# A decoder layer: bias sums, two evictions, a cast and the first moves put on other engines, under a new order

### Which function is being tuned?

```python
q = split_heads(x @ Wq + bq)
k = split_heads(x @ Wk + bk)
v = split_heads(x @ Wv + bv)
att = jnp.einsum('bhqd,bhkd->bhqk', q, k) * scale
att = jnp.where(mask, att, -jnp.inf)       # causal
att = jax.nn.softmax(att, axis=-1)
y = jnp.einsum('bhqk,bhkd->bhqd', att, v)
x = layernorm(x + y @ Wo + bo)             # then the cross-attention, then:
x = layernorm(x + bitlinear(silu(bitlinear(x, w_gate)) * bitlinear(x, w_up), w_down))
```

### What was edited?

- The sums of |bk| and |bq| (b_sum) come from two ScalarE activations with accumulation, in place of two VectorE reductions, and the matmul that adds them to the bound runs first, in place of last.
- Pieces 1 and 3 of b = 0 are evicted by VectorE, in place of ScalarE; pieces 0, 2 and 4 to 7 stay on ScalarE.
- For the first group of heads (g = 0), the moves of pieces 0 and 1 are halved: SyncE issues those of side 0 and GpSimd those of side 1. Before, GpSimd issued piece 0's and SyncE piece 1's.
- Both parts of pieces 4 to 7 of b = 0 are made by GpSimd; before, the high part was ScalarE's and the low part VectorE's.
- ORDER is another string: 1981 units in place of 1984, since there are 56 stirs in place of 59. Its other units are the same, in another order.

```diff
--- before.py
+++ after.py
@@ -43,50 +43,50 @@
 LAST_ORDER = [(0, 0), (0, 1), (1, 0), (0, 2), (0, 3), (1, 1), (1, 2), (1, 3)]
 
 
-STIRS = 59
+STIRS = 56
 WARM_UP = 36
 PARTS, LAST_PARTS = [(0, 4), (4, 4)], [(0, 4), (4, 2), (6, 2)]
 
 ORDER = (
-    "rr6r0sr1sgr2sr3sr6r1wr0ggfgm23m01m45r6m01m23m45r6m01m23r4m01fffm56m23m01a45a23w6aa01w4a23am56m01om23m45w6ssa"
...
+    "rr6r0r1ssr2r3ssr6gwggfffffr0r6gm23m01m45r6m01m23m45r6m01m23r4m01m56fm23m01a45a23m45w6w0aa23ssa45om23aa45ffa0"
...
 )
 
 
@@ -134,6 +134,8 @@
 
     def first_mover(g, n):
         return "pool" if n % 2 == BY_POOL else ("sp", "act")[g % 2]
+
+    shared = ((0, 0), (0, 1))
 
     assert P % D == 0 and T == 2 * BANK and 2 * TK == P and SH < HALF and C == 2 * P and F == 2 * BANK
 
@@ -256,7 +258,7 @@
 
     first = ranges(0)
     for n in range(NP):
-        first += [Unit("kq", 0, n, "act")]
+        first += [Unit("kq", 0, n, "dve" if n in (1, 3) else "act")]
         first += [Unit("v", 0, t, "dve") for t in tiles(n - SLOTS + 1)[::2]] if n in (SLOTS - 1, SLOTS) else []
     chains = {"a": [], "o": [], "m": [], "r": first, "s": [Unit("split", 0, n) for n in range(NP)], "p": [], "w": crossing() + context(0) + weights(),
               "g": [Unit("move", 0, i) for i in moves],
@@ -356,7 +358,7 @@
         off_pick = sb("off_pick", [TK + H, H, TK], BF16)
         headmask, oddmask = sb("headmask", [P, HC]), sb("oddmask", [P, 2])
         half_c = sb("half_c", [P, TH])
-        first_out = sb("first_out", [P, 1])
+        first_out = sb("first_out", [P, 1 + 2 * CC])
         round_c, unround_c = sb("round_c", [P, 1]), sb("unround_c", [P, 1])
         wsum, wmean, wscale = sb("wsum", [P, 3]), sb("wmean", [P, 3]), sb("wscale", [P, 3])
         wdq = sb("wdq", [P, 3])
@@ -484,6 +486,7 @@
         pool_ready, consts_ready, masks_ready, ones_moved = (
             sem(n) for n in ("pool_ready", "consts_ready", "masks_ready", "ones_moved"))
         tops_ready, scale_ready, unscale_ready, mask_ready = (sem(n) for n in ("tops_ready", "scale_ready", "unscale_ready", "mask_ready"))
+        sums_ready = sem("sums_ready")
         wsum_ready, wscale_ready = sem("wsum_ready"), sem("wscale_ready")
         tern_rounded, tern_ready, tern_cast = sem("tern_rounded"), sem("tern_ready"), sem("tern_cast")
         ctx_loaded, biased = sem("ctx_loaded"), sem("biased")
@@ -513,7 +516,11 @@
         def wait_moved(engine, b, g, n):
 
             by_sp = first_mover(g, n) == "sp"
-            if b == 0 and not by_sp:
+            if (g, n) in shared:
+                if b == 0:
+                    engine.wait_ge(first_moved[g][n], MOVED // 2)
+                engine.wait_ge(moved[g][n], MOVED * b + MOVED // 2)
+            elif b == 0 and not by_sp:
                 engine.wait_ge(first_moved[g][n], MOVED)
             else:
                 engine.wait_ge(moved[g][n], MOVED * (b + by_sp))
@@ -541,12 +548,12 @@
             first = (g // GE * QC + h) * 2
             return [first, first + 1]
 
-        def move_piece(engine, b, g, n, done):
+        def move_piece(engine, b, g, n, done, sides=(0, 1)):
 
             t, _, h = pieces[n]
             heads = slice(g * HG // 2, (g + 1) * HG // 2)
             for j, i in enumerate((K_PART, Q_PART)[t]):
-                for s in range(2):
+                for s in sides:
                     at, first = slice(s * HALF + j * D, s * HALF + (j + 1) * D), (g % GE * 2 + s) * P // (2 * GE)
                     dst = (k_stack[at, b % 2, heads, h * BANK:(h + 1) * BANK], q_stack[at, b % 2, h, heads, :])[t]
                     engine.dma_start(dst, pieces_sb[n % SLOTS][first:first + P // (2 * GE), i, :]).then_inc(done[g][n % SLOTS], 16)
@@ -557,9 +564,9 @@
                 if b > 1:
 
                     sp.wait_ge(scores_ready, 2 * ((b - 2) * NS + after[b - 2][1, g]))
-                for n in [n for n in pieces_of(g, h) if b > 0 or first_mover(g, n) == "sp"]:
+                for n in [n for n in pieces_of(g, h) if b > 0 or first_mover(g, n) == "sp" or (g, n) in shared]:
                     sp.wait_ge(low_ready, b * NP + n + 1)
-                    move_piece(sp, b, g, n, moved)
+                    move_piece(sp, b, g, n, moved, (0,) if b == 0 and (g, n) in shared else (0, 1))
 
             def load_shift(b, c, g):
                 m = shift_of[b, c, g]
@@ -689,8 +696,8 @@
                     slot_left(pool, b, 0, n % SLOTS)
                 else:
                     slot_left(pool, b - 1, CC - 1, n % SLOTS)
-                if (b, n) == (1, 0):
-                    pool.wait_ge(low_ready, NP)
+                if (b, n) == (0, SLOTS):
+                    pool.wait_ge(low_ready, SLOTS)
                 pool.wait_ge(act_taken, find["kq", b, n].taken)
                 pool.tensor_copy(dst[:, 0, :], src).then_inc(high_ready, 1)
                 pool.wait_ge(high_ready, m + 1)
@@ -699,9 +706,9 @@
             for u in order:
                 if u.kind == "move" and u.b == 0:
                     g, h = u.idx
-                    for n in [n for n in pieces_of(g, h) if first_mover(g, n) == "pool"]:
+                    for n in [n for n in pieces_of(g, h) if first_mover(g, n) == "pool" or (g, n) in shared]:
                         pool.wait_ge(low_ready, n + 1)
-                        move_piece(pool, u.b, g, n, first_moved)
+                        move_piece(pool, u.b, g, n, first_moved, (1,) if (g, n) in shared else (0, 1))
                     if (g, h) == (1, 1):
                         make_masks()
                         pool.drain()
@@ -720,7 +727,7 @@
                     pool.wait_ge(res_loaded[u.idx], 16 * (u.b + 1))
                     for t in tiles(u.idx):
                         pool.tensor_tensor(xt[:, t, :], xt[:, t, :], bo_b[:], ALU.add).then_inc(biased, 1)
-                if u.kind == "split" and u.b > 0:
+                if u.kind == "split" and (u.b > 0 or u.idx >= SLOTS):
                     split(u.b, u.idx)
                 if u.kind == "qcast":
                     e, r = u.idx
@@ -862,10 +869,11 @@
                         for n in begun:
                             project(find["kq", 0, n], [0])
                         pe.wait_ge(consts_ready, 1)
+                        pe.wait_ge(sums_ready, 2)
+                    pe.matmul(ps[:, k, 0:2], ones[:], b_sum[:], start=True, stop=False)
                     pe.wait_ge(tops_ready, b + 1)
                     for d in range(CC):
-                        pe.matmul(ps[:, k, 0:2], ones[:], v_top[:, d, :], start=(d == 0), stop=False)
-                    mm = pe.matmul(ps[:, k, 0:2], ones[:], b_sum[:], start=False, stop=True)
+                        mm = pe.matmul(ps[:, k, 0:2], ones[:], v_top[:, d, :], start=False, stop=(d == CC - 1))
                 elif kind == "v":
                     if b == 0 and u.idx == 0:
                         pe.wait_ge(v_loaded, 32)
@@ -1166,7 +1174,10 @@
             act.dma_start(bk_c[:], bk).then_inc(bias_loaded[1], 16)
             act.dma_start(bq_c[:], bq).then_inc(bias_loaded[0], 16)
             act.wait_ge(pool_ready, 5)
-            act.activation(first_out[:], round_c[:], ACT.Identity, bias=round_c[:, 0:1])
+            act.activation(first_out[:, 0:1], round_c[:], ACT.Identity, bias=round_c[:, 0:1])
+            for t, bias in enumerate((bk_c, bq_c)):
+                act.wait_ge(bias_loaded[1 - t], 16)
+                act.activation(first_out[:, 1 + CC * t:1 + CC * (t + 1)], bias[:], ACT.Abs, accum_out=b_sum[:, t:t + 1]).then_inc(sums_ready, 1)
             o_turns = [u for u in order if u.kind == "turn"]
             for u in order:
                 if u.kind == "scores":
@@ -1187,12 +1198,10 @@
                         act.wait_ge(consts_ready, 1)
                         act.wait_ge(low_ready, n + 1)
                         move_piece(act, u.b, g, n, first_moved)
-                if u.kind == "split" and u.b == 0:
+                if u.kind == "split" and u.b == 0 and u.idx < SLOTS:
                     n = u.idx
-                    if n >= SLOTS:
-
-                        slot_left(act, 0, 0, n % SLOTS)
-                    act.wait_ge(act_taken, find["kq", 0, n].taken)
+                    taken = find["kq", 0, n]
+                    act.wait_ge(act_taken if taken.taker == "act" else dve_taken, taken.taken)
                     act.activation(pieces_sb[n % SLOTS][:, 0, :], full[:, n % 2, :], ACT.Copy).then_inc(high_ready, 1)
                 if u.kind == "abs":
                     n = u.idx
@@ -1248,7 +1257,14 @@
             def take(u):
                 kind, k, b, R = u.kind, u.bank, u.b, room_of(u)
                 dve.wait_ge(unit_ready, u.ready)
-                if kind == "bound":
+                if kind == "kq":
+                    n = u.idx
+                    side, e, h = pieces[n]
+                    dve.wait_ge(scale_ready, 1)
+                    if n >= 2:
+                        dve.wait_ge(low_ready, n - 1)
```

(45 more changed lines are left out.)

### What did one profiled run look like?

The page is one execution under the profiler, slowest core; times in us unless marked ns, Lnnn a source line. Parts: engine busy times, 40 slices in busy tenths (PEclk is TensorE's granted clock), DMA queues, the critical chain, the costliest instruction groups (busy, mean ns, idle before and its releaser), DMA issues.

```text
span 837.2 us, 20734 instructions
## 1 busy us (share of the span) xinstructions
PE 785.0 (94%) x7712; PEld 387.7 (46%) x7738; DVE 687.3 (82%) x1261; ACT 575.8 (69%) x752; POOL 345.0 (41%) x582
## 2 busy tenths in 40 slices
PE   8799999999999999999999999999999998999996
PEld 6444355354553434534454343543545443445644
DVE  5999998768998799877999689884899848836698
ACT  3267965458866588655885679856697579864595
POOL 5742345314542345422544234454424404452344
PEclk9899999999999999999999999999999999999999
DMA  6542002200211000110130011020010000010001
GB/s 179 144 112 73 11 20 65 71 20 14 52 52 46 20 21 2 39 59 17 30 84 27 12 28 46 2 80 10 21 27 27 20 2 26 3 51 2 2 1 52
DMA packets 37188, 32.88 MB, mean 39 GB/s; under 512 B 9828, under 2 KB 33252, under 8 KB 37092
## 3 DMA queue, kind: packets, MB, share of 16 engines
q1 hardware_dynamic: 33844, 28.93, 12.3%
q0 software_dynamic: 1536, 1.58, 0.8%
q10 hardware_dynamic: 1712, 1.05, 0.5%
HBM read 14.55 MB, written 4.19 MB: 22 GB/s over the span
## 4 chain that ended last, share of the span: by engine, by line
PE 58%; DVE 26%; ACT 5%; issue 5%; POOL 3%; DMA 1%; SPq 1%; POOLq 0%; DVEq 0%; ACTq 0%
DVE shift L1410 12%; PE ps L1055 10%; PE ps L837 8%; PE ps L1040 6%; PE ps L1018 6%; PE ps L850 4%; PE ps L916 3%; PE ps L989 2%; PE ps L1001 2%; PE ps L801 2%; PE ps L946 2%; PE ps L958 2%; POOL xt L776 2%; DVE stats L1319 2%; PE ps L826 2%
## 5 line engine op out<-in xcount | busy, mean ns | idle before, releaser
L1410 DVE TENSOR_REDUCE shift<-ps 128x2 f32<-128x1024 f32 (+2 forms) x320 | 343.8, 1112 | 38.4 <-PE ps L1018 21.1
L1161 ACT ACTIVATE probs<-ps 128x1024 f32<-128x1024 f32 (+3 forms) x384 | 294.1, 811 | 113.0 <-PE ps L1040 110.3
L1055 PE MATMUL ps<-probs,v_aug 128*32 128x512 f32 (+3 forms) x1536 | 158.4, 500 | 0.3 <-ACT probs L1161 0.3
L716 POOL TENSOR_SCALAR_AFFINE_SELECT probs<-probs 128x512 f32<-128x512 f32 x128 | 81.4, 645 | 154.5 <-ACT probs L1161 153.7
L1018 PE MATMUL ps<-k_stack,q_stack 48*128 48x512 f16 (+3 forms) x768 | 115.6, 330 | 12.3 <-DVE shift L1410 6.3
L1040 PE MATMUL ps<-q_stack,k_stack 49*128 49x512 f16 (+3 forms) x768 | 115.0, 329 | 11.6 <-DVE shift L1410 4.2
L1040 PEld LDWEIGHTS ps<-q_stack,k_stack 49*128 49x128 f16 x768 | 37.8, 93 | 107.6 <-ACT probs L1161 35.5
L1018 PEld LDWEIGHTS ps<-k_stack,q_stack 48*128 48x128 f16 x768 | 41.3, 94 | 98.0 <-DVE shift L1410 34.5
L1102 ACT ACTIVATE full<-ps,bias_scaled,kq_scale 128x512 f32<-128x512 f32 x32 | 24.9, 779 | 42.2 <-PE ps L850 28.5
L1024 PE MATMUL ps<-causal,pick_h 64*128 64x64 bf16 x1024 | 53.2, 190 | 0.0
L1024 PEld LDWEIGHTS ps<-causal,pick_h 64*128 64x128 bf16 x1024 | 46.8, 96 | 13.2 <-issue 0.5
(11 more groups left out here) (238 smaller groups left out, 1371.2 us busy)
## 6 DMA issues: line engine op xcount, KB each, us to landing
q_stack<-part_sb SPq DMA_DIRECT2D x168, 32.0 KB, 2.0
k_stack<-part_sb SPq DMA_DIRECT2D x144, 32.0 KB, 2.0
xT<-in_x_cols SPq DMA_DIRECT2D x8, 512.0 KB, 4.8
xt<-in_x SPq DMA_DIRECT2D x8, 512.0 KB, 4.0
out_x<-xt SPq DMA_DIRECT2D x7, 512.0 KB, 3.0
q_stack<-shiftT SPq DMA_DIRECT2D x128, 1.0 KB
k_stack<-part_sb POOLq DMA_DIRECT2D x48, 32.0 KB, 2.0
region<-in_w_gate SPq DMA_DIRECT2D x4, 256.0 KB, 3.2
```

Of the source, the lines that this page charges most:

```text
L716: pool.affine_select(out=blk, in_=blk, compare_op=ALU.is_ge, fill=0.0, base=0, pattern=[[0, HG], [1, P]], channel_multiplier=-1).then_inc( ...
L1055: mm = pe.matmul(ps[DV * i:DV * (i + 1), SUM_BANK, off:BANK], v_aug[:, kb, at:at + DV], probs_of(b, n)[:, i, :], start=first, stop=last)
L1161: act.activation(probs_of(b, n)[:, 2 * p:2 * p + 2, :], pair(u)[:, :, 0:BANK - off], ACT.Exp, scale=exp_scale).then_inc(probs_ready, 1)
L1410: dve.tensor_reduce(to[:, :, pairs[0]:pairs[-1] + 1, qb % TH], pair(u)[:, :, 0:len(pairs) * w].rearrange("p j (h w) -> p j h w", w=w), AX. ...
```

### How long did it take before?

| | before |
|---|---|
| time, median of 3 | 839.31 us (838.5 to 842.38) |
| profiled execution, time | 839.25 us |
| its span | 837.2 us |
| PE busy | 785.0 us (94%), 7712 matmuls |
| DVE busy | 687.3 us (82%) |
| ACT busy | 575.8 us (69%) |
| POOL busy | 345.0 us (41%) |
| mean granted TensorE clock | 0.992 |
| stirs (PE, pick_h 128 x 256) | 236 matmuls, 32.6 us, 274 ns each |
| chain that ended last, by engine | PE 58%, DVE 26%, ACT 5%, issue 5%, POOL 3% |

### What happened to the run time?

New time over old: 0.997, so close to no change.

The kernel after the change takes 836.48 us (median of 22 executions, 833.68 to 839.42), the kernel before 838.72 (median of 22). The ratio is 0.997, with a 95% interval of 0.9961 to 0.9978: 2.2 us less, 0.3%.

What follows compares the result with a forecast made beforehand. The prediction took VectorE's chain as the bound up to the first score matmul, then a full VectorE, and TensorE from 100 us on. Its terms, 1.9 + 1.4 = 3.3 us, gave 836.0 us, range 830.5 to 841.0.

Steps and rivals of the forecast that it cites:

- Bias sums off VectorE's chain, 0.4 us: Before the first score matmul: two bias sums of 0.16 us leave VectorE's chain, worth about 0.4 us with their gaps.
- A step of 1.0 us from one low part to the next in place of 1.33: In the opening: low parts come every 1.0 us, so the second piece is about 0.8 us sooner, the fourth 1.5.
- First score matmul at about 20.3 us: End of the opening chain: sooner pieces and moves split over two queues bring it 1.9 us sooner than 22.17 us.
- VectorE's 1.4 us less, where it is full from 20 to 30 us: Behind the first score matmul: four low parts of 0.69 us leave VectorE, two evictions of 0.7 come, 1.4 us less.
- Three stirs fewer, at most 1.6 us: On TensorE: three of 59 stirs of four matmuls go, 1.6 us at most, much of it idle time otherwise.
- The new order taken as zero, 4 us either way: Across the whole kernel: the new order touches everything, could not be priced, and counted as zero, some 4 us either way.
- The other side: GpSimd's casts and subtracts for pieces 4 to 7 precede causal masks, the order opens middle stalls; kernel ends at 843 us.

### Why was the prediction right, and where its steps were not?

The forecast was 836.0 us, likeliest within 0.5%, for a sum of 3.3 us: 1.9 us from a sooner first score matmul and 1.4 us from less work on VectorE, with the new order taken as zero. The kernel took 836.48 us against 838.72, 2.2 us less. The time was met by luck: the 1.9 us of the sum did not come, and the order taken as zero brought about as much.

**The main cause.** The 2.2 us come from the new order of the work behind the opening (the units up to the first output unit, about 40 us), on top of an opening in which neither the changes of engine nor the new order gains by itself. With all changes of engine and the new opening, but the old order behind it, the kernel took 838.94 us (ratio 0.9995, 0.9981 to 1.0009), as before; with the new order there as well, 836.48 (0.9970, 0.9961 to 0.9978). The changes of engine alone made the kernel slightly slower (839.57 us; 1.0011, 1.0002 to 1.0021), and the new order alone left it at 839.64 (1.0013, 0.9999 to 1.0026). The profiles fit this, one execution of each: the order alone loses 1.5 us up to the first exponential and wins 1.0 behind it, up to the first layer norm; the changes of engine alone lose 1.8 us up to there and win nothing; both together win 0.7 us and then 1.7.

How the new order saves the time stays open. From 60 to 100 us TensorE is idle for 1.4 us in place of the 2.7 with the old order behind the opening, but from the first exponential to the first layer norm it is 6.57 in place of 6.85. Nor is the place settled. The two most alike profiles are the old order behind the opening (clock 0.996) and the new one with as many stirs (matmuls whose result nobody reads; clock 0.995): their spans differ by 3.7 us, 0.85 us of it up to the first exponential, 1.70 from there to the first layer norm, and 1.15 behind.

**Bias sums off VectorE's chain, 0.4 us.** The chain lost them: the values for the bound were ready at 10.54 us in place of 10.90. Whether it gained is not shown. In the kernel after, ScalarE's first eviction begins at 12.61 us in place of 13.14, but over the nine kernels with this change it begins anywhere from 12.49 to 13.83 us, in six of them at 13.12 or later, since TensorE reached the bound's matmuls between 10.47 and 11.82 us (11.05 before). The profile of the kernel after is an early one.

**A step of 1.0 us from one low part to the next in place of 1.33, with every second eviction on VectorE.** Right with the new order: the low parts (what the float16 cast of a piece lost) begin at 14.08 and the fourth at about 17.03 (17.72 less 0.69), 0.98 us apart. With the old order, the same placing gives 1.85 us, because each second cast waits 1.48 us for VectorE's eviction. The estimate counted engines' durations and left out in which order they stand in the queues. It also had four pieces ahead of the first score matmul, where the chain of waits passes through the first two only.

**First score matmul at about 20.3 us.** Wrong, and this is the step that failed: it stood at 22.15 us against 22.17. The forecast moved the whole chain forward by the sooner issue of the moves (the DMAs that bring the pieces to where the score matmuls read them) and so kept the landing time of the profile before, 2.10 us. In the kernel after it is 3.69 us, because ScalarE's moves of the second head group are issued at the same time. With those moves alone put later, the first score matmul came at 20.68 us. By the Trainium skill, page "DMA: Bandwidth & Descriptors", section "Queues, rings and completion order", the queues run on the same 16 DMA engines, each of which takes turns between the queues that have work for it. The trace agrees: with the third queue at work from 14 to 22.2 us the moves of the other two took a median of 3.3 and 3.6 us in place of 2.0 and 2.2, while all DMAs together moved 107 GB/s in place of 66. But the kernel with those moves later took 838.28 us, for TensorE then waited 5.18 us at the second head group. A sooner start of the first group was bought from the second, in both directions.

**VectorE's 1.4 us less, where it is full from 20 to 30 us.** The work went (685.6 us in all in place of 687.3), but not there: the low parts that GpSimd took over stood at 44.73 us and later in the kernel before. From 40 to 60 us VectorE is busy for 17.76 us in place of 19.52. That it falls from 9.66 to 8.24 us from 20 to 30 us is mask casts done before. The price isn't settled: with pieces 4 to 7 split by ScalarE and VectorE again the kernel took 837.36 us, 0.9 us more, with intervals of 0.9968 to 0.9997 and 0.9961 to 0.9978. In the old order the splits on GpSimd made no difference (839.57 us against 839.80).

**Three stirs fewer, at most 1.6 us, much of it idle otherwise.** Right, and the runs resolve no effect: three fewer in the old remainder gave 838.44 us against 838.94, three more in the new one 835.96 against 836.48.

**The new order taken as zero, 4 us either way.** Mis-sized: it is the largest term, 2.1 us by the ratios or 2.5 by the medians (838.94 - 836.48) behind the opening. It offset the 1.9 us that did not come. The other side, stalls of causal masks behind GpSimd's splits and an end at 843 us, did not come: the slowest of the 22 executions took 839.42 us.

### What carries over to other kernels?

Where every engine has a fixed order of work, a change of placing and a change of order are one change: neither of them alone gained here (839.57 and 839.64 us, against 838.72 before), and together they gave 2.2 us. Ahead of pricing a transfer by its landing time in the old profile, ask which other queues will issue in the same microseconds, and whether the transfers put off are those that the next stage waits for. And follow a small gain by milestones (first score, first exponential, first norm), since the total hides that one term failed and another covered it. Take them from several executions, and take a whole stretch, not the window of it that shows the gain best.

### What did the runs show of the hardware?

A small VectorE operation can be held by GpSimd until its instruction ends. The scaling `shift_h<-shift` of 128 x 16 takes a median of 175 ns over its 32 calls. The timelines of the kernel before, and then of the kernel with the old order and only the changes ahead of the first score matmul, show its first call:

```profile
28.95 0.97 POOL L665 MEMSET off_pick<- 80x1024 bf16 x1
29.19 0.77 DVE L1417 TENSOR_SCALAR shift_h<-shift 128x16 f16<-128x16 f32 x1
```

```profile
30.09 1.14 POOL L673 TENSOR_SCALAR_AFFINE_SELECT off_pick<-off_pick 64x1024 bf16<-64x1024 bf16 x1
30.53 0.73 DVE L1432 TENSOR_SCALAR shift_h<-shift 128x16 f16<-128x16 f32 x1
```

In both it ends 0.03 to 0.04 us behind GpSimd's instruction (29.96 against 29.92, 31.26 against 31.23), and so it does in the kernel with all changes of engine in the old order (31.73 against 31.70), in that with the new order alone (30.40 against 30.37) and in the kernel after, where it began so near the end that it took 0.18 us (29.23 against 29.20). Where it ran clear of GpSimd's mask instructions, as in the kernel with ScalarE's moves later, it took 0.19 us. This agrees with the Trainium skill, page "SBUF — State Buffer", section "SBUF: two separate sides", by which GpSimd and a VectorE operation in a mode that uses two ports take a shared pair of ports as a lock, whichever starts first, for the whole instruction. That this operation runs in such a mode is an inference; no row shows its mode. It lies in the chain of waits: of the 0.7 us that the kernel after is ahead at the first exponential, 0.59 are this operation (0.77 against 0.18 us), which is a matter of where it falls beside GpSimd's mask work. In the three other kernels with the same engines and the same opening (two with the old order behind it, one with three more stirs) it took 0.17 to 0.25 us, so it comes with the new opening.

TensorE's granted clock differs between executions of one kernel, and the time goes with it: ten executions of the kernel with moves and loads put later ran from 833.66 us at a mean granted clock of 0.995 to 842.11 us at 0.985. A single profile therefore says little about a difference of 2 us, and so do the milestones above, where only one execution stands behind each.
